# A decoder layer on eight cores: scores from four 32-row strips of one bank set, and a new order of the cross-attention's steps

## The chip, the cores and the metric

The kernel runs on all 8 cores of one Trainium2 chip (two dies of four cores). Each core runs the same program. The metric is the device time in microseconds of the slowest core, as the median over runs. TensorE (PE) multiplies, VectorE (DVE) does reductions and elementwise work, ScalarE (ACT) does activations and copies, GpSimd (POOL) does elementwise work on on-chip memory only, and SyncE (SP) starts the DMAs.

## The reference

Batch 2, 512 tokens, 128 channels. Three parts follow one another, each with a residual and a layer norm behind it:

```
x = layernorm(x + mamba(x))                       # in-projection, causal conv, selective scan over 16 states, out-projection
x = layernorm(x + cross_attention(x, ctx, mask))  # 16 heads of 8 channels, 77 context tokens
x = layernorm(x + ffn(x))                         # routed 8-expert self-attention, then an 8-expert MoE

# cross_attention
wq = heads(x @ Wq); wk = heads(ctx @ Wk); wv = heads(ctx @ Wv)
scores = einsum('bhqd,bhkd->bhqk', wq, wk) / sqrt(8)
scores = scores - (1 - mask) * 1e9 - causal * 1e9
out = softmax(scores) @ wv
```

## The kernel before

**Split.** Core `4b + own` computes output rows `128*own` to `128*own + 127` of batch `b`. All four cores of a batch repeat the scan, the cross-attention and the keys and values for all 512 tokens; only the last part is for the core's own 128 tokens. Every instruction stands in an order written out by hand, one list for each engine; semaphores are the only links between the lists.

**Scan.** 16 units (`UNITS`): 2 halves of 256 tokens (`hf`) by 8 pairs of states. For a unit, TensorE spreads B and C over the partitions (`spread_b`, `spread_c`), VectorE forms the input and runs the scan (`scan_input`, `scan`), ScalarE computes the decays and copies C, GpSimd multiplies states by C (`products`), and TensorE sums the products into y (`add_states`, the last three of them behind the loop). VectorE does extra steps at fixed units: `gated` (y times gate), `mixer_residual`, `x1_norm`.

**Cross-attention.** The stage works on four blocks of 128 tokens, `i` = 0 to 3. The sixteen heads are laid side by side: `k_diag` is [128 channels, 16 heads x 77 keys = 1232 columns] (`FLAT`), zero outside a head's own 8 channels. Before the change `key_scores` multiplies Wq into `k_diag` once, in units 3 to 5 of the scan, so that a block's scores are x1T times the result. Per block:

- `x_scores(i)` (PE): 1232 f32 columns in three matmuls of 512, 512 and 208, each followed by a bf16 one that adds the mask. Banks 0 to 2 for even blocks, 3 to 5 for odd ones (`x_bank`).
- `x_max(i)`, `x_subtract(i)` (DVE): 1232 columns each; block 0 first adds a causal table.
- `x_exp(i)` (ACT), `x_transposes(i)` (PE, ten transposes back into the block's own banks), `x_take(i)` (ACT, two copies to on-chip memory), `x_values(i)` (PE, ten matmuls with 27 columns), `x_finish(i)` (DVE: divide, add residual; three small instructions).
- After blocks 1 and 3: `x2_stats`, `x2_norm` (DVE), then `n_transposes`, `logits` (PE) and the router's gates (DVE).

`fill(name, bank)` issues `FILL[name]` bf16 matmuls of 512 columns whose result nobody reads. Names in rows: `soft` holds the transposed weights, `late` the masked scores of block 0, `xp` the scores less their maximum, `x` stands for x1 too.

Of the kernel before, what the change touches and what calls it, by code (L numbers as in the profile page):

```python
# [23 lines left out]
P = 128  # L24
# [18 lines left out]
HC = 3  # L43
E = 8
# [23 lines left out]
FILL = {"query0": 0, "T0": 0, "T1": 0, "T2": 2, "T3": 4, "V0": 0, "V1": 0, "V2": 2, "V3": 4, "S2": 0, "S3": 0, "parts0": 4, "norm0": 3, "norm1": 2, "weigh0": 2, "weigh1": 2, "exp": 6, "apT": 2, "weighted": 2, "norm2": 10, "n2T": 2, "gelu": 4}  # L68
# [34 lines left out]
def decoder_layer(nc, a, out):  # L103
    with ExitStack() as ctx:
# [73 lines left out]
        late = sb("late", [P, FLAT + 4 * T + 4 * E * P])  # L178
# [7 lines left out]
        x1T = sb("x1T", [P, HALVES, TH])  # L186

# [11 lines left out]
        mask_parts = sb("mask_parts", [96, FLAT], BF16)  # L199
# [61 lines left out]
        xs_masked, ap_, akT = after_scan(FLAT), after_scan(T), after_scan(T)  # L261
# [37 lines left out]
        WQK = 7  # L299
# [10 lines left out]
        def spread_bank(g):  # L310
# [15 lines left out]
            "wout_psum", "dve_chain", "var_ready", "rstd_ready", "resid_ready", "x1_ready", "x1T_psum", "x1T_ready", "wqk_psum", "wqk_ready",  # L326
# [14 lines left out]
        def _(sp):  # L341
# [27 lines left out]
            sp.wait_ge(s["fills_ready"], 6)  # L369
            for part in range(0, 96, 32):  # L370
                sp.dma_start(mask_parts[part:part + 1, :].rearrange("p (h t) -> p h t", h=NH),
                             mask_small[part:part + 1, :].unsqueeze(1).to_broadcast([1, NH, S2])
                             ).then_inc(s["masks_ready"], 16)
# [6 lines left out]
        def _(pe):  # L380
# [86 lines left out]
            pe.wait_ge(s["fills_ready"], 6)  # L467
# [107 lines left out]
            for u in range(UNITS):  # L575
# [10 lines left out]
                if u in (3, 4, 5):  # L586
                    key_scores(u - 3)
# [8 lines left out]
            def x_scores(i):  # L596
                hf, k = divmod(i, KH)
                if i >= 2:

                    pe.wait_ge(s["xpT_ready"], i - 1)  # L600
                    fill(f"S{i}", x_bank(i))
                else:

                    pe.wait_ge(s["scan_done" if i else "dbu_done"], UNITS)
                    pe.wait_ge(s["crep_ready"], UNITS)
                pe.wait_ge(s["x1T_ready"], hf + 1)
                pe.wait_ge(s["wqk_ready"], -(-FLAT // 512))
                for c in range(0, FLAT, 512):
                    w = min(512, FLAT - c)
                    at = x_bank(i) + c // 512  # L610
                    pe.matmul(ps[:, at, 0:w], x1T[:, hf, P * k:P * k + P], k_diag[:, c:c + w], start=True, stop=False)  # L611
                    mm = pe.matmul(ps[:, at, 0:w], ones_bf[0:96], mask_parts[:, c:c + w], start=False, stop=True)
                mm.then_inc(s["xs_psum"], 1)

            def x_transposes(i):

                pe.wait_ge(s["xsub_done"], i + 1)
                fill(f"T{i}", x_bank(i))
                pe.wait_ge(s["xexp_done"], i + 1)
                for j in range(CH):  # L620
                    rows = chunk(j)[1]
                    tr = pe.transpose(ps[0:rows, x_bank(i) + j // 4, P * (j % 4):P * (j % 4) + P],  # L622
                                      xp[:, i % 2, P * j:P * j + rows], ident)
# [1006 lines left out]
```

## Time and profile before

| | us |
|---|---|
| median of 3 runs | 187.38 |
| lowest, highest | 187.18, 201.56 |
| the profiled execution | 187.53 |
| its span (slowest core, 6) | 185.7 |
| spans of the eight cores | 179.8 to 185.7 |
| PE, DVE, ACT, POOL busy on core 6 | 156.1, 124.1, 68.7, 68.2 |

The profiled execution takes 187.53 us, of which 185.7 us lie between the first and the last instruction of core 6 and 1.8 us around them. The rows below are of core 6 where no other core is named. A busy PE is not PE at its peak: its clock has two levels, 2.4 GHz (granted clock 1.00) and 1.2 GHz (0.50).

### The profile page before, as it was taken

Reading aid. Unit: us, or ns where it says so; the run is one execution under the profiler, and the core shown is the slowest. Engines: PE = TensorE matmul, PEld = TensorE weight load, DVE = VectorE, ACT = ScalarE, POOL = GpSimd, SP = SyncE. Lnnn points to the kernel's source line nnn. Section 1 sums busy time; section 2 is a strip of 40 time slices with the busy share of each in tenths; the row PEclk is TensorE's granted clock in tenths of the full one; section 3 lists DMA queues with packets and bytes.
Section 4 is the critical chain, followed back from the end, with each engine's and each line's share of the span. In section 5 each row is a group of like instructions: output and inputs, shape, how many; then the busy total and the mean of one; then the engine's idle time right before and its main releaser. Section 6 shows DMA issues by size and latency. Waiting matters only on the chain.

```text
span 185.7 us, 2275 instructions; the slowest of 8 cores (179.8 to 185.7 us)
## 1 busy us (share of the span) xinstructions
PE 156.1 (84%) x790; PEld 102.2 (55%) x790; DVE 124.1 (67%) x222; ACT 68.7 (37%) x151; POOL 68.2 (37%) x65
## 2 busy tenths in 40 slices
PE   6999892966997676897399989898999999989960
PEld 5788681322452232573144686586548878936650
DVE  0273799999899989999989763855724636024273
ACT  2032678581498644534200550273020032142210
POOL 3037005999564666537550010141057200000231
PEclk9999999696699889969759999999655899999996
DMA  3999910000000000000000000000000000000000
GB/s 58 271 262 285 287 49 0 0 2 2 4 0 0 0 0 0 0 2 0 0 4 0 0 0 0 5 0 0 0 0 4 0 0 0 0 4 0 0 0 16
DMA packets 9517, 5.82 MB, mean 31 GB/s; under 512 B 840, under 2 KB 9173, under 8 KB 9506
## 3 DMA queue, kind: packets, MB, share of 16 engines
q1 hardware_dynamic: 9506, 5.68, 11.7%
q8 instruction: 6, 0.10, 0.2%
q14 instruction: 5, 0.04, 0.1%
HBM read 5.60 MB, written 0.07 MB: 31 GB/s over the span
## 4 chain that ended last, share of the span: by engine, by line
PE 54%; DVE 18%; ACT 9%; POOL 8%; issue 7%; DMA 2%; DVEq 0%; POOLq 0%; SPq 0%; ACTq 0%
DVE states L969 7%; PE ps L512 6%; PE ps L639 5%; PE ps L722 5%; PE ps L611 5%; PE ps L729 4%; DVE ps L943 4%; PE ps L410 4%; ACT decay L1312 4%; POOL prod L1497 3%; PE ps L391 3%; PE ps L403 3%; PE ps L622 2%; DMA const<-in_consts 2%; PE ps L713 2%
## 5 line engine op out<-in xcount | busy, mean ns | idle before, releaser
L512 PE MATMUL ps<-prod,const 128*128 128x512 f32 x60 | 34.3, 704 | 4.9 <-POOL prod L1497 4.8
L1497 POOL TENSOR_TENSOR prod<-states,c_rep 128x1024 f32<-128x1024 f32 x10 | 23.5, 2351 | 18.1 <-ACT c_rep L1331 10.4
L1508 POOL TENSOR_TENSOR rstd<-var_eps,minus_half 128x2 f32<-128x2 f32 (+1 forms) x6 | 3.9, 656 | 64.6 <-DVE var_eps L1001 64.6
L969 DVE TENSOR_TENSOR_SCAN states<-decay,ps 128x1024 f32<-128x1024 f32 x11 | 25.1, 2286 | 1.4 <-DVE ps L951 1.0
L512 PEld LDWEIGHTS ps<-prod,const 128*128 128x128 f32 x60 | 12.6, 223 | 18.3 <-issue 11.5
L943 DVE TENSOR_TENSOR ps<-du,ps 128x1024 f32<-128x1024 f32 x16 | 19.6, 1228 | 1.0
L1312 ACT ACTIVATE decay<-delta,neg_a 128x255 f32<-128x255 f32 x44 | 18.6, 496 | 1.0 <-DVE delta L899 1.0
L391 PE MATMUL ps<-pick_bf,ident_bf 128*128 128x512 bf16 x51 | 15.2, 418 | 0.0
L1497 POOL TENSOR_TENSOR prod<-states,xT 128x1024 f32<-128x1024 f32 x5 | 11.7, 2347 | 7.3 <-DVE states L969 5.4
L611 PE MATMUL ps<-k_diag,x1T 128*128 128x512 f32 (+1 forms) x24 | 12.6, 616 | 1.7 <-ACT c_rep L1331 1.0
L489 PE MATMUL ps<-bc_parts,sel 96*128 96x256 bf16 x32 | 6.6, 289 | 8.1 <-DVE ps L943 8.1
L489 PEld LDWEIGHTS ps<-bc_parts,sel 96*128 96x128 bf16 x32 | 2.7, 101 | 19.1 <-issue 19.0
L969 DVE TENSOR_TENSOR_SCAN states<-early,ps 128x1024 f32<-128x1024 f32 x5 | 11.4, 2287 | 1.3 <-ACT carry L1324 0.7
L1368 ACT ACTIVATE xp<-xp 128x1232 f32<-128x1232 f32 x4 | 4.9, 1230 | 19.8 <-DVE xp L1081 19.8
L639 PEld LDWEIGHTS ps<-v_diag,soft 128*128 128x128 f32 (+1 forms) x80 | 9.5, 196 | 1.7 <-ACT soft L1381 1.6
L639 PE MATMUL ps<-v_diag,soft 128*128 128x27 f32 (+1 forms) x80 | 9.8, 275 | 0.6 <-ACT soft L1381 0.5
L722 PE MATMUL ps<-prod,w_k 128*128 128x256 f32 x32 | 10.3, 449 | 0.0
L1331 ACT ACTIVATE c_rep<-ps 128x512 f32<-128x512 f32 x11 | 6.5, 594 | 9.9 <-PE ps L500 9.9
L729 PEld LDWEIGHTS ps<-w_v,prod 128*128 128x128 f32 x64 | 9.3, 209 | 0.5
L729 PE MATMUL ps<-w_v,prod 128*128 128x128 f32 x64 | 9.3, 293 | 0.0
L1186 DVE TENSOR_TENSOR prod<-nT,ps 128x512 f32<-128x512 f32 x8 | 5.4, 683 | 5.5 <-PE ps L713 5.5
L611 PEld LDWEIGHTS ps<-k_diag,x1T 128*128 128x128 f32 x24 | 5.1, 227 | 6.3 <-issue 6.0
(226 smaller groups left out, 283.7 us busy)
## 6 DMA issues: line engine op xcount, KB each, us to landing
w<-in_L_ffn_w SPq DMA_DIRECT2D x2, 512.0 KB, 7.2
early<-in_L_attn_conv_k SPq DMA_DIRECT2D x1, 512.0 KB, 5.5
w_k<-in_L_ffn_k_proj SPq DMA_DIRECT2D x1, 512.0 KB, 7.0
w_v<-in_L_ffn_v_proj SPq DMA_DIRECT2D x1, 512.0 KB, 8.3
w_q<-in_L_ffn_q_proj SPq DMA_DIRECT2D x1, 512.0 KB, 9.2
w_o<-in_L_ffn_o_proj SPq DMA_DIRECT2D x1, 512.0 KB, 7.8
xp<-in_consts SPq DMA_DIRECT2D x1, 385.0 KB
const<-in_consts SPq DMA_DIRECT2D x1, 258.0 KB, 5.4
```

Source lines behind the costliest of these rows:

```text
L391: pe.matmul(bank(at), ident_bf[:], pick_bf[:].rearrange("p k t -> p (k t)"), start=True, stop=True)
L410: mm = pe.matmul(ps[:, conv_bank(hf, g), 0:TH], conv_k[:, t, P * g:P * g + P], xsT[:, g, TH * hf + t:TH * hf + t + TH], start=(t == 0), st ...
L489: mm = pe.matmul(ps[:, u % 2, TH * i:TH * (i + 1)], sel32[:, 2 * m + i, :], bc_parts[:, hf, :], start=True, stop=True)
L512: mm = pe.matmul(bank(y_bank(hf)), ident, products_of[u][:, HV * i:HV * (i + 1), :], start=(m == 0 and i == 0), stop=(m == PAIRS - 1 and i ...
L611: pe.matmul(ps[:, at, 0:w], x1T[:, hf, P * k:P * k + P], k_diag[:, c:c + w], start=True, stop=False)
L639: mm = pe.matmul(ps[:, XAV, HD1 * h0:HD1 * (h0 + HC)], xpT[i % 2][0:rows, j, :], v_diag[0:rows, j, :], start=(j == 0), stop=True, skip_gro ...
L722: mk = pe.matmul(ps[:, K_BANKS[hf], 0:TH], w_k[:, e, :], xe[:, g % 4, i, :], start=(e == 0), stop=(e == E - 1), skip_group_check=True)
L729: mv_ = pe.matmul(ps[:, V_BANKS[hf], P * k:P * (k + 1)], xe[:, g % 4, i, P * k:P * k + P], w_v[:, e, :], start=(e == 0 and k == 0), stop=( ...
L943: dve.tensor_tensor(d_bu.rearrange("p (n h) t -> p n h t", n=2), du[:, hf].unsqueeze(1).to_broadcast([P, 2, HV, TH]), halves_of(u % 2).uns ...
L969: dve.tensor_tensor_scan(states[:, u % 2].rearrange("p q t -> p (q t)"), decay[u % 3].rearrange("p q t -> p (q t)"), d_bu.rearrange("p q t ...
L1312: act.activation(decay[u % 3][:, q, 1:], delta[:, hf, h, 1:], ACT.Exp, scale=neg_a[:, h, n:n + 1]).then_inc(s["decay_ready"], 1)
L1497: pool.tensor_tensor(products_of[u].rearrange("p (n h) t -> p n h t", n=2), states[:, u % 2].rearrange("p (n h) t -> p n h t", n=2), c_rep ...
```

## The change

- **Query instead of keys.** `key_scores` (three matmuls) and its three ScalarE copies go. In their place `x_query(hf)` computes the query of a half (one matmul of 256 columns) and `query_take(hf)` copies it to `qT` on ScalarE, between `x1_transposes` and the scores.
- **Four strips.** Heads 4g to 4g+3 lie in rows 32g to 32g+31, so the scores of strip g are a matmul over 32 rows with 308 columns, into bank g. Four of these are followed by four mask matmuls over 3 rows each. The mask rows are made by 12 DMAs in place of 3, and the memset of the mask buffer goes.
- **One set of banks.** All blocks use banks 0 to 3 for scores. The transposes go to banks 4 and 5 and the upper half of bank 7. `x_scores(i)` waits for `x_subtract(i-1)`; `x_transposes(i)` waits until block i-1's copies and its `x_finish` are done. `x_take` is three copies (256, 512, 512 columns), and `x_values` may begin after two.
- **Order.** On TensorE `x_scores(1)` moves behind `project_out(1)`, `x_scores(2)` ahead of `x_values(0)`, `n_transposes(0)` behind `x_values(2)`, `logits(0)` behind `x_transposes(3)`; the fills V2 (two) and V3 (four) go. On VectorE `mixer_residual(0)` and `x1_norm(0)` come one unit earlier, `gated(1)` ahead of `x_subtract(0)`, and the router column `simn` goes to GpSimd, behind unit 0's products.

```diff
@@ PE
-            def key_scores(c):
...
-                pe.matmul(ps[:, WQK, 0:w], wq[:], k_diag[:, 512 * c:512 * c + w], start=True, stop=True).then_inc(s["wqk_psum"], 1)
+            def x_query(hf):
+
+                pe.wait_ge(s["x1T_ready"], hf + 1)
+                pe.matmul(ps[:, out_bank(hf), 0:TH], wq[:], x1T[:, hf, :], start=True, stop=True).then_inc(s["q_psum"], 1)
...
             def x_scores(i):
                 hf, k = divmod(i, KH)
...
+                if i:
+
+                    pe.wait_ge(s["xsub_done"], i)
...
+                pe.wait_ge(s["qT_ready"], hf + 1)
+                for g in range(GROUPS):
+                    rows = slice(ROWS * g, ROWS * (g + 1))
+                    pe.matmul(ps[:, g, 0:GW], qT[rows, hf, P * k:P * k + P], k_diag[rows, GW * g:GW * (g + 1)],
+                              start=True, stop=False)
+                for g in range(GROUPS):
+                    mm = pe.matmul(ps[:, g, 0:GW], ones_bf[ROWS * g:ROWS * g + 3, :], mask_parts[ROWS * g:ROWS * g + 3, :],
+                                   start=False, stop=True)
                 mm.then_inc(s["xs_psum"], 1)
 
             def x_transposes(i):
 
-                pe.wait_ge(s["xsub_done"], i + 1)
-                fill(f"T{i}", x_bank(i))
+                if i:
+                    pe.wait_ge(s["xpT_ready"], 3 * i)
+                    pe.wait_ge(s["x2p_ready"], i)
+                else:
+                    pe.wait_ge(s["scan_done"], UNITS)
+                    pe.wait_ge(s["g_ready"], HALVES)
+                fill(f"T{i}", XT_BANK)
                 pe.wait_ge(s["xexp_done"], i + 1)
@@ DVE, the scan loop and behind it
-                if u == PAIRS + 4:
+                if u == PAIRS + 3:
                     mixer_residual(0)
-                if u == PAIRS + 6:
+                if u == PAIRS + 5:
                     x1_norm(0)
@@ ACT
-                if u in (5, 6, 7):
-                    key_take(u - 5)
+            query_take(0)
@@ POOL, behind the products of unit 0
+                pool.wait_ge(s["simrn_ready"], 1)
+                pool.tensor_tensor(simn[:], sim, sim_rn[:], ALU.mult).then_inc(s["simn_ready"], 1)
```

TensorE's list at the second, third and fourth blocks, before (L611 and L612 are scores and mask, L622 transposes, L639 values, L550 x1's transposes, L391 fills, L652 `n_transposes`):

```order
L622 MATMUL ps<-const,xp 80x128
L639 MATMUL ps<-v_diag,soft 128x27 x10
L550 MATMUL ps<-const,x 128x128 x2
L611 MATMUL ps<-k_diag,x1T 128x512
L612 MATMUL ps<-mask_parts,ones_bf 128x512
L611 MATMUL ps<-k_diag,x1T 128x512
L612 MATMUL ps<-mask_parts,ones_bf 128x512
L611 MATMUL ps<-k_diag,x1T 128x208
L612 MATMUL ps<-mask_parts,ones_bf 128x208
L639 MATMUL ps<-v_diag,soft 128x27 x10
```

The same stretch of TensorE's list now (L608 and L611 are scores and mask, L628 transposes, L645 values, L557 x1's transposes, L563 the query):

```order
L557 MATMUL ps<-const,x 128x128 x2
L563 MATMUL ps<-x1T,x_wq 128x256
L608 MATMUL ps<-k_diag,qT 128x308 x4
L611 MATMUL ps<-mask_parts,ones_bf 128x308 x4
L645 MATMUL ps<-v_diag,soft 128x27 x10
L628 MATMUL ps<-const,xp 128x128 x9
L628 MATMUL ps<-const,xp 80x128
L645 MATMUL ps<-v_diag,soft 128x27 x10
L608 MATMUL ps<-k_diag,qT 128x308 x4
L611 MATMUL ps<-mask_parts,ones_bf 128x308 x4
```

The third block's scores now stand ahead of the first block's values, and the second block's transposes behind them; between the two runs of values there are ten transposes where six score and mask matmuls of up to 512 columns stood.

VectorE's list from the end of the scan to the first block's finish, before (L1073 causal add, L1074 maximum, L1081 subtract, L979 `gated`, L1019 the residual):

```order
L1029 TENSOR_TENSOR v_diag<-ps,const 128x30x8
L1036 TENSOR_TENSOR simn<-small,sim_rn 128x16
L1038 TENSOR_SCALAR gate_s<-gate_s 128x16
L1039 RECIPROCAL gates<-gate_s 128x16
L1073 TENSOR_TENSOR late<-ps,const 128x1232
L1074 TENSOR_REDUCE xs_max<-late 128x16
L1081 TENSOR_TENSOR xp<-late,xs_max 128x1232
L1074 TENSOR_REDUCE xs_max<-ps 128x16
L1081 TENSOR_TENSOR xp<-ps,xs_max 128x1232
L979 TENSOR_TENSOR gT<-zT,ps 128x512
L1019 TENSOR_TENSOR ps<-x,ps 128x256
```

And now (L1068 causal add, L1070 maximum, L1078 subtract, L986 `gated`, L1026 the residual, L1014 `x1_norm`):

```order
L1068 TENSOR_TENSOR ps<-ps,const 128x4x308
L1070 TENSOR_REDUCE xs_max<-ps 128x16
L1036 TENSOR_TENSOR v_diag<-ps,const 128x30x8
L986 TENSOR_TENSOR gT<-zT,ps 128x512
L1078 TENSOR_TENSOR xp<-ps,xs_max 128x1232
L1026 TENSOR_TENSOR ps<-x,ps 128x256
L996 BN_STATS stats<-ps 128x6 x2
L999 BN_AGGR mv<-stats 128x2 x2
L1008 TENSOR_SCALAR var_eps<-mv 128x2
L1070 TENSOR_REDUCE xs_max<-ps 128x16
L1014 TENSOR_SCALAR x<-ps,mv,rstd 128x128 x2
L1078 TENSOR_TENSOR xp<-ps,xs_max 128x1232
```

The gate, and with it the residual of the second half, moves ahead of three of the five passes over 1232 columns that stood before it.

## Rows read from the trace of the kernel before

**Rows 1.** The page: the chain that ended last, by engine.
```profile
PE 54%; DVE 18%; ACT 9%; POOL 8%; issue 7%; DMA 2%; DVEq 0%; POOLq 0%; SPq 0%; ACTq 0%
```

**Rows 2.** Spans and mean granted TensorE clock of two cores.
```profile
core 3: 180.9 us, clock 0.929
...
core 6: 185.7 us, clock 0.891
```

**Rows 3.** Core 6, timeline in the scan: start, us, engine, line, operation [idle before].
```profile
21.34 1.83 SPq L371 DMA_DIRECT2D mask_parts<-mask_small  x3
...
32.32 2.93 POOL L1487 TENSOR_TENSOR sim_rn<-sim_ss,minus_half 128x16 f32<-128x16 f32 x1
...
43.38 3.78 PE L512 MATMUL ps<-prod,const 128*128 128x512 f32 x4 [2.90 <-POOL prod L1497]
...
48.88 2.29 DVE L969 TENSOR_TENSOR_SCAN states<-early,ps 128x1024 f32<-128x1024 f32 x1 [0.67 <-ACT carry L1324]
...
57.64 0.22 POOL L1546 TENSOR_TENSOR carried<-carry,first_decay 128x16 f32<-128x16 f32 x1 [0.19 <-ACT first_decay L1318]
```

**Rows 4.** Core 6, timeline from the scan's end to the second half's gate.
```profile
91.76 2.29 DVE L969 TENSOR_TENSOR_SCAN states<-decay,ps 128x1024 f32<-128x1024 f32 x1 [0.20 <-DVE ps L951]
...
92.19 2.04 PE L611 MATMUL ps<-k_diag,x1T 128*128 128x512 f32 x2 [1.00 <-ACT c_rep L1331]
...
97.61 1.44 DVE L1073 TENSOR_TENSOR late<-ps,const 128x1232 f32<-128x1232 f32 x1 [0.74 <-PE ps L612]
...
100.03 3.62 PE L512 MATMUL ps<-prod,const 128*128 128x512 f32 x8
...
105.40 0.69 DVE L979 TENSOR_TENSOR gT<-zT,ps 128x512 f32<-128x512 f32 x1 [0.58 <-PE ps L512]
```

**Rows 5.** Core 6, timeline of the blocks.
```profile
107.19 1.25 PE L622 MATMUL ps<-const,xp 128*128 128x128 f32 x10
...
108.48 1.13 ACT L1379 ACTIVATE soft<-ps 128x1152 f32<-128x1152 f32 x1 [0.69 <-PE ps L622]
...
110.90 0.38 ACT L1335 ACTIVATE x1T<-ps 128x256 f32<-128x256 f32 x1 [1.13 <-PE ps L550]
...
111.25 0.29 DVE L1091 TENSOR_TENSOR x2p<-xav,x 128x128 f32<-128x128 f32 x1
...
111.59 1.10 PE L611 MATMUL ps<-k_diag,x1T 128*128 128x512 f32 x2 [0.72 <-ACT x1T L1335]
...
114.17 2.31 PEld L639 LDWEIGHTS ps<-v_diag,soft 128*128 128x128 f32 x20
...
126.22 0.16 DVE L1111 TENSOR_SCALAR g_ss<-ps 128x2 f32<-128x2 f32 x1 [3.07 <-PE ps L664]
...
129.70 0.17 DVE L1135 SCALAR_TENSOR_TENSOR g_open<-g_l,g_ex 128x16 f32<-128x16 f32 x1 [1.08 <-ACT g_ex L1393]
```

**Rows 6.** Stretches: busy time of PE, PEld, DVE, ACT, POOL, granted clock; core 6.
```profile
90.50:97.40 6.90, 5.90 (x13) 2.61 (x12) 6.10 (x7) 0.98 (x2) 3.87 (x2) 0.51 0.01 2
105.40:110.40 5.00, 5.00 (x48) 5.00 (x46) 2.75 (x9) 3.27 (x5) 0.70 (x1) 1.00 0.00 0
...
131.50:145.20 13.70, 13.14 (x46) 8.15 (x46) 6.21 (x24) 1.57 (x4) 7.31 (x12) 0.50 0.01 1
```

**Rows 7.** The same view of core 3.
```profile
132.00:146.00 14.00, 12.50 (x78) 9.12 (x76) 8.61 (x33) 2.33 (x6) 7.43 (x12) 1.00 0.00 1
```

**Rows 8.** Core 0: a stretch, and ten transposes in the timeline.
```profile
123.70:127.10 3.40, 3.40 (x15) 2.26 (x12) 1.37 (x6) 1.27 (x3) 0.13 (x1) 0.51 0.00 0
...
123.55 2.25 PE L622 MATMUL ps<-const,xp 128*128 128x128 f32 x10
```

**Rows 9.** First instruction of `x_finish`, four blocks: first and last start; cores 6, 3, 0.
```profile
L1088 DVE RECIPROCAL xrec<-ps x4: 249/257/258, 110.6 to 132.3; 128x16 f32<-128x16 f32 x4
...
L1088 DVE RECIPROCAL xrec<-ps x4: 247/257/257, 110.6 to 132.0; 128x16 f32<-128x16 f32 x4
...
L1088 DVE RECIPROCAL xrec<-ps x4: 247/256/258, 107.3 to 129.6; 128x16 f32<-128x16 f32 x4
```

More of the change, by code:

```diff
@@ L43 @@
 HC = 3
+GROUPS = 4
+ROWS = P // GROUPS
+GH = NH // GROUPS
+GW = GH * S2
 E = 8
@@ L368, in _ @@
             sp.wait_ge(s["masksmall_ready"], 1)
[L369 to L373, printed above, removed]
+            for part in range(3):
+                for g in range(GROUPS):
+                    row = ROWS * g + part
+                    sp.dma_start(mask_parts[row:row + 1, :].rearrange("p (h t) -> p h t", h=GH),
+                                 mask_small[32 * part:32 * part + 1, :].unsqueeze(1).to_broadcast([1, GH, S2])
+                                 ).then_inc(s["masks_ready"], 16)
             sp.wait_ge(s["x3_ready"], 1)
@@ L621, in x_transposes @@
                     rows = chunk(j)[1]
[L622 to L623 removed]
+                    at, col = (XT_BANK + j // 4, P * (j % 4)) if j < 8 else (XAV, TH + P * (j - 8))
+                    tr = pe.transpose(ps[0:rows, at, col:col + P], xp[:, i % 2, P * j:P * j + rows], ident)
                 tr.then_inc(s["xpT_psum"], 1)
@@ L634, in x_values @@
                     pe.wait_ge(s["vone_ready"], 1)
-                fill(f"V{i}", XAV)
-                pe.wait_ge(s["xpT_ready"], i + 1)
-                for j in range(CH):
+                for n, j in enumerate([8, 9] + list(range(8))):
+                    if n in (0, 6):
+                        pe.wait_ge(s["xpT_ready"], 3 * i + (3 if n else 2))
                     h0, rows = chunk(j)
                     mm = pe.matmul(ps[:, XAV, HD1 * h0:HD1 * (h0 + HC)], xpT[i % 2][0:rows, j, :],
-                                   v_diag[0:rows, j, :], start=(j == 0), stop=True, skip_group_check=True)
+                                   v_diag[0:rows, j, :], start=(n == 0), stop=True, skip_group_check=True)
                 mm.then_inc(s["xav_psum"], 1)
             def n_transposes(hf):
-                pe.wait_ge(s["x1T_ready"], HALVES)
+                pe.wait_ge(s["qT_ready"], HALVES)
                 if hf:
@@ L1155, in _ @@
             x_max(0)
+            context_values()
+            gated(1)
             x_subtract(0)
+            mixer_residual(1)
             x_max(1)
+            x1_norm(1)
             x_subtract(1)
-            gated(1)
-            mixer_residual(1)
-            x1_norm(1)
+            router_gates()
+            x_max(2)
             x_finish(0)
-            x_max(2)
+            x_subtract(2)
             x_finish(1)
-            x_subtract(2)
             x2_stats(0)
```

114 lines of the change are left out of this document (46 added, 68 removed).

## The prediction

> **What bounds the kernel now.** I read the chain first: TensorE has 54% of it, VectorE 18% [rows 1]. Then the cores: core 3 ends at 180.9 us with a mean clock of 0.929, core 6 at 185.7 with 0.891 [rows 2], so it matters where the clock is low, and the slowest core is asked. Then the timeline of core 6, in the two places that the change touches. In the scan VectorE goes from unit to unit without a wait of note; the longest stall that the removed work could touch is 0.67 us [rows 3]. From the scan's end at 94.05 (91.76 + 2.29) the chain is in the cross-attention: scores at the low clock, the sums, the gate at 105.40, and four blocks whose `x_finish` steps start at 110.6 (first) and 132.3 (last) [rows 4, 9]. There almost every step is on the path in turn; TensorE, ScalarE and VectorE hand a block round, and TensorE fills the gaps with the other blocks' scores. Last come the stretches: the clock is low from 90.5 to 97.4 and from 131.5 to 145.2 [rows 6].
>
> **The scan.** Three matmuls (the full 512-column shape costs about 1.1 us at the full clock [rows 5]) and three ScalarE copies leave. They lie beside VectorE's work; only the stall ahead of unit 5 (0.67 us) [rows 3] could shrink. Against that `simn` goes to GpSimd behind the first root, where GpSimd is the late one (TensorE waits 2.90 us for its products before 43.38 [rows 3]). The nearest row for a 128x16 multiply is 0.22 us, with its own wait 0.3; the high bound is the 2.93 us of the root beside it, which is a power and not a multiply [rows 3]. I take 0.3, so the scan ends where it did: 0, bounds -0.7 and +2.6. The 12 mask DMAs at 1.83/3 = 0.6 us each end their issue near 21.3 + 7.3 = 28.6 us [rows 3], 60 us before their first reader; nothing but the output is queued behind them on SP. The memset that leaves was hidden under the loads. `mixer_residual(0)` and `x1_norm(0)` keep their work; one unit earlier lets TensorE transpose x1, spread the last C and make the query before the last scan. The query (half a 512-column matmul, 0.5 us) and its copy (0.38 us [rows 5]) of the first half are therefore covered; the cover would fail only if the norm came 2 us later.
>
> **Price of a block's scores.** Before, at the full clock: 114.17 - 111.59, with the last matmul some 2.8 us, at the low clock 97.6 - 92.2 = 5.4 [rows 4, 5]. The trace has no 32-row strips. High bound: the strips run one after another and the columns are the same 1232, so 2.8. Low bound: they run wholly beside each other, 308/1232 of it, 0.7. Between lies the loading of weights: twenty loads for the values take 2.31 us, 0.115 each [rows 5]; eight of them for four f32 strips are 0.92, with the last strip's columns and masks 1.3. I take 1.3 (2.6 at the low clock), since the short values matmuls also go at the pace of their loads.
>
> Here a rule bears on it. "TensorE: Matmul & The Clock Gate" of the Trainium skill (Part 3: Packing small matmuls) has strips of different row groups run concurrently, 3.07 times faster for four strips of 32 rows with 512 columns; no run here shows it yet. By it a block would take 2.8/3.07 = 0.9, and the sum below would be about 1.2 us shorter over three blocks. "TensorEngine Tiling (Array Packing)" (Tiling Modes, Key Properties) adds that a change of mode drains the engine, which every switch between strips and whole-array work here would pay.
>
> **From the scan's end to the gate.** `x_scores(0)` may start at about 91.4 (VectorE's last input is done just ahead of the scan at 91.76 [rows 4]) and takes 2.6 at the low clock: 94.0. The sums of unit 13 take 3.4 to 3.8 at the low clock (row at 43.38 [rows 3]), those of 14 and 15 1.8 each (3.62/2 [rows 4]): 97.4, 99.1, 100.8. The gate starts at 100.9 and not at 105.40 [rows 4]. VectorE has by then added, taken one maximum (2 x 1.44 [rows 4]) and idled; `simn` is gone from its list. But one maximum and two subtracts that stood ahead of the gate now stand behind it.
>
> **From the gate to the first values.** Before, gate to copy of x1's second half is 110.90 - 105.40 = 5.5 us [rows 4, 5]. VectorE was busy for 2.8 of the first 5.0 us [rows 6]; the 2.2 us of waiting, for TensorE and for GpSimd's root, now cover most of one subtract and one maximum, 2 x 1.44 = 2.9: 100.9 + 5.5 + 0.7 = 107.1. Behind it come what the change adds to this path: copy 0.38, query 0.5, its copy 0.38 and hand-offs: 108.5. `x_scores(2)` 1.3, values 2.3, so the first finish starts at 112.2, against 110.6 [rows 9].
>
> **The blocks.** A block's ring has transposes 1.25, copies (1.13 + 0.26 before; 1.4 for three), values 2.3, finish 111.25 + 0.29 - 110.63 = 0.9 [rows 5, 9]. With one bank set `x_transposes(i)` waits for finish i-1, so the rings stand one behind another; only the overlap of values with the third copy (0.5) comes back. Second finish: 112.2 + 0.9 + 1.2 + 1.4 + 2.3 - 0.5 = 117.5. Then scores(3) 1.3 ahead of T2 (0.43 of fill, 1.2), copies, values: 123.6. On ScalarE the third exp and on TensorE three fills, then T3 behind four fills (finish 0.9 + 0.86 + 1.2), logits 1.1: the gate length reads at 127.7 against 126.22 [rows 5], since `logits(0)` stands behind T3. The router's steps lose their 1.08 us wait for the exponential [rows 5]; the last finish starts at 132.2 against 132.3 [rows 9]. At a full clock the stage is **even**: 4.5 us won at the gate, lost again in the serial rings.
>
> **The clock.** That sum holds the clock at 1.00 from 97.4 to 131.5. The rows say how near it is: core 0 falls to 0.50 from 123.7 to 127.1, in the midst of this stage, and core 6 falls at 131.5, behind the fourth block's values [rows 6, 8]. After the change TensorE's wide work in the stage shrinks: three sets of scores from 2.8 to 1.3, six fills less, and longer waits between the short values (about 1.3 us before T1 and as much before the second values). A stretch from 108 to 112 then holds values, a wait and little else. So I expect the clock to fall in the stage on most cores, and surely on the slowest, and to come back only when transposes and the seven fills of blocks 2 and 3 stand close, near 120 to 126. Price of low clock: from the last finish to the end core 3, at the full clock, takes 180.9 - 132.0 = 48.9, core 6 185.7 - 132.3 = 53.4, with 13.7 us at the low level: 4.5/13.7 = 0.33 us per us [rows 2, 6, 7, 9]. Core 0's four finishes span 22.3 against core 3's 21.4 for 3.4 us low, 0.26 [rows 8, 9]. Ten us low, 0.3 each: +3.0.
>
> **Sum.** Scan 0, stage 0, clock +3.0, on the profiled execution's 187.53, which stands 0.15 above the median of 187.38: **190.5 us**.
>
> **Rivals.**
> 1. *The low clock holds through the stage* (slower): from the first values to the last fills TensorE runs at half speed. Three runs of values 2 us more each, T1 to T3 one each (2.25 against 1.25 [rows 5, 8]), fills and scores 4: +13 on TensorE, 0.5 of it on the path: +6.5, less with the late stretch shortened: 193 to 197, mid 195. It decides against 2% once the clock is low for more than 3.75/0.33 = 11 us. For it: the rings have no wide work. Against: on core 0 it came back after one stretch.
> 2. *The clock stays up*: the sum without its last term, 186.5 to 188.5. For it: core 3 keeps 1.00 from 132.0 to 146.0, where core 6 does not [rows 6, 7], so what is just enough differs little from what is not.
> 3. *Gain*: TensorE's clock comes back before the sums rather than at 97.4, the gate stands at 98.4, and strips cost 0.7: -2.5 and -1.5: 183.5, with the late stretch shortened 182. Against: TensorE waits as long before the scores as it did.
> 4. *The strips don't run beside each other* (the change doesn't do what it says): 1.5 us more for scores(1) in part, (2) and (3), +3.5, but then more columns hold the clock: 191.5.
>
> **How the numbers follow.** Forecast (a fall of 6 to 14 us, 189 to 192.5) 0.45; rival 1 0.17; rival 2 0.15; rival 3 0.13; rival 4 0.10. A change of 2% (3.75 us, the bounds 183.6 and 191.1) is about what a measurement of this kernel can tell from none. Faster 0.09 (of rival 3); slower 0.17 + 0.17 of the forecast + 0.07 of rival 4 = 0.41; within 0.50. Range 184.5 to 196: it leaves out most of rival 3 and the end of rival 1.
>
> **What would show it.** The gate's start (100.9 for 105.4); a block's scores on TensorE 1.3 at the full clock; the first finish 1.6 us later and the last one even in a core without a fall; granted clock 0.50 for some 10 us between the first and the last finish. I am wrong if the clock stays up, if VectorE's passes over four banks cost more than 1.44, or if a strip's switch stalls TensorE.

## The result and the profile after

The changed kernel takes 195.32 us (median of 4 runs, 194.97 to 196.66) against 187.47 us for the kernel before beside it: a ratio of 1.044, 95% interval 1.0385 to 1.0496. It is slower by 7.9 us. One execution of the kernel before, of 201.56 us, was in a slower state of the chip and is left out of the ratio. The profiled execution takes 195.1 us, and its slowest core is core 1 with a span of 193.2 us; the other cores end at 190.1 to 192.4.

The mean granted clock of the slowest core, and the chain of work that ended last (answers to [rows 1, 2]):

```profile
core 1: 193.2 us, clock 0.838
```
```profile
PE 50%; DVE 21%; issue 9%; POOL 8%; ACT 6%; DMA 3%; SPq 1%; POOLq 0%; DVEq 0%; ACTq 0%
```

The clock was 0.891 on the slowest core before. First the timeline of core 1 from the last scan to the second half's gate, answering to [rows 4]:

```profile
92.27 2.29 DVE L976 TENSOR_TENSOR_SCAN states<-decay,ps 128x1024 f32<-128x1024 f32 x1 [0.20 <-ACT decay L1312]
...
94.01 0.80 PE L608 MATMUL ps<-k_diag,qT 32*128 32x308 f32 x8 [0.57 <-ACT qT L1339]
94.61 0.34 PE L611 MATMUL ps<-mask_parts,ones_bf 3*128 3x308 bf16 x4
94.88 3.70 PE L519 MATMUL ps<-prod,const 128*128 128x512 f32 x8
...
100.33 0.69 DVE L986 TENSOR_TENSOR gT<-zT,ps 128x512 f32<-128x512 f32 x1 [2.10 <-PE ps L519]
```

The gate stands 8.1 us behind the last scan's start, where it stood 13.6 behind it (105.40 - 91.76 [rows 4]). Four strips of scores take 0.80 us together, and no gap shows at the switch back: the masks start at 94.61, the whole-row sums at 94.88. So the front part of the change works. Now the blocks on TensorE, answering to [rows 5]:

```profile
108.92 3.25 PE L645 MATMUL ps<-v_diag,soft 128*128 128x27 f32 x20
113.22 2.37 PE L628 MATMUL ps<-const,xp 128*128 128x128 f32 x10 [1.05 <-issue]
116.64 4.44 PE L645 MATMUL ps<-v_diag,soft 128*128 128x27 f32 x20 [1.05 <-ACT soft L1379]
121.00 1.41 PE L608 MATMUL ps<-k_diag,qT 32*128 32x308 f32 x8
...
126.82 4.44 PE L645 MATMUL ps<-v_diag,soft 128*128 128x27 f32 x20 [1.05 <-ACT soft L1379]
...
134.33 1.26 PE L628 MATMUL ps<-const,xp 128*128 128x128 f32 x10
...
136.64 2.38 PE L645 MATMUL ps<-v_diag,soft 128*128 128x27 f32 x20 [0.27 <-ACT soft L1379]
```

Read the two shapes that repeat. Values take 4.44 us at 116.64 and 126.82 and 2.38 at 136.64; transposes take 2.37 at 113.22 and 1.26 at 134.33. The same instructions cost twice as much in between, and everything else waits for them. The view by stretches says why (stretch, its length, busy time of PE, PEld, DVE, ACT, POOL, the granted clock); it answers to [rows 6]:

```profile
79.60:89.80 10.20, 10.20 (x35) 7.42 (x35) 9.46 (x9) 2.19 (x5) 2.96 (x2) 0.50 0.00 0
110.30:134.20 23.90, 20.74 (x93) 16.75 (x93) 8.22 (x21) 5.94 (x10) 3.04 (x4) 0.50 0.00 1
141.00:151.20 10.20, 8.82 (x31) 5.60 (x32) 4.91 (x19) 1.57 (x4) 5.44 (x9) 0.50 0.00 0
```

From 110.3 to 134.2 the clock is at its low level, 1.2 GHz, and again from 141.0 to 151.2: 34.1 us of the stage and what follows it, against 13.7 us on core 6 before [rows 6]. At the scan's end it is the other way round: here the clock is back at 89.8, ahead of the last scan, where core 6 before was low from 90.5 to 97.4. The other cores have 30.7 to 37.5 us behind the scan, but in other pieces. Core 0 has 17.0 + 3.5 + 13.6, also 34.1:

```profile
108.60:125.60 17.00, 14.52 (x70) 12.46 (x70) 7.66 (x18) 2.48 (x5) 2.53 (x4) 0.50 0.01 1
129.00:132.50 3.50, 3.50 (x12) 1.89 (x11) 0.84 (x3) 0.98 (x2) 0.00 (x0) 0.51 0.00 0
135.90:149.50 13.60, 12.55 (x45) 8.03 (x45) 7.53 (x34) 1.67 (x5) 5.84 (x9) 0.50 0.00 0
```

The first step of `x_finish` (first and last start), core 1, answers to [rows 9]:

```profile
L1086 DVE RECIPROCAL xrec<-ps x4: 250/258/258, 112.2 to 140.8; 128x16 f32<-128x16 f32 x4
```

From the first to the last it takes 28.6 us, where it was 21.7 [rows 9].

**A second, smaller loss lies in the scan.** From the first to the last scan's start it takes 64.4 to 65.3 us on the eight cores, and 63.3 to 64.1 before. `mixer_residual(0)` stands one unit earlier, and one of its steps, on 2 columns, now falls under a product of GpSimd. VectorE and GpSimd of core 1 after, then the same VectorE step of core 6 before:

```profile
76.96 1.27 DVE L1008 TENSOR_SCALAR var_eps<-mv 128x2 f32<-128x2 f32 x1
...
75.87 2.34 POOL L1498 TENSOR_TENSOR prod<-states,xT 128x1024 f32<-128x1024 f32 x1 [2.06 <-DVE states L976]
```
```profile
81.57 0.17 DVE L1001 TENSOR_SCALAR var_eps<-mv 128x2 f32<-128x2 f32 x1
```

It ends at 76.96 + 1.27 = 78.23, and the product at 75.87 + 2.34 = 78.21. All eight cores show the same 1.27 us and an end 0.02 to 0.03 us behind the product's; before, no GpSimd instruction ran beside the step. "SBUF — State Buffer" of the Trainium skill (SBUF: two separate sides) says that GpSimd and a VectorE instruction in a two-port mode, or with two inputs from on-chip memory, take one shared pair of ports, and that the one which starts first holds it for its whole instruction. The two ends agree with that; that this step ran in such a mode is not shown.

### The profile page after: what moved, and what is told of

Its sections match the earlier page's. It is cut to its first block, busy times and chain, and to the rows that moved or that the text cites. A ratio compares the mean times of both kernels' runs of the same rounds, so it can differ in the third digit from the quotient of the medians.

```text
span 193.2 us, 2290 instructions; the slowest of 8 cores (190.1 to 193.2 us)
## 1 busy us (share of the span) xinstructions
PE 154.7 (80%) x794; PEld 104.3 (54%) x794; DVE 122.2 (63%) x221; ACT 68.2 (35%) x154; POOL 68.9 (36%) x65
## 4 chain that ended last, share of the span: by engine, by line
PE 50%; DVE 21%; issue 9%; POOL 8%; ACT 6%; DMA 3%; SPq 1%; POOLq 0%; DVEq 0%; ACTq 0%
PE ps L519 7%; DVE states L976 7%; PE ps L645 6%; PE ps L729 5%; DVE ps L950 4%; PE ps L736 4%; PE ps L628 4%; PE ps L417 4%; DMA x<-in_x 3%; POOL prod L1498 3%; PE ps L398 3%; PE ps L536 2%; ACT decay L1312 2%; PE ps L608 2%; POOL sim_rn L1486 1%
## 5 line engine op out<-in xcount | busy, mean ns | idle before, releaser
L519 PE MATMUL ps<-prod,const 128*128 128x512 f32 x60 | 35.9, 733 | 5.6 <-POOL prod L1498 5.5
L645 PE MATMUL ps<-v_diag,soft 128*128 128x27 f32 (+1 forms) x80 | 14.5, 345 | 2.4 <-ACT soft L1379 2.4
L645 PEld LDWEIGHTS ps<-v_diag,soft 128*128 128x128 f32 (+1 forms) x80 | 14.1, 275 | 3.6 <-issue 3.6
L398 PE MATMUL ps<-pick_bf,ident_bf 128*128 128x512 bf16 x45 | 14.5, 447 | 0.0
L729 PE MATMUL ps<-prod,w_k 128*128 128x256 f32 x32 | 9.8, 432 | 0.0
L1086 DVE RECIPROCAL xrec<-ps 128x16 f32<-128x16 f32 x4 | 1.0, 256 | 13.4 <-PE ps L645 13.4
L1312 ACT ACTIVATE early<-delta,neg_a 128x255 f32<-128x255 f32 x20 | 8.5, 498 | 0.0
L628 PE MATMUL ps<-const,xp 128*128 128x128 f32 (+1 forms) x40 | 7.2, 348 | 1.5 <-issue 1.1
```

What stands on the lines that cost most here:

```text
L398: pe.matmul(bank(at), ident_bf[:], pick_bf[:].rearrange("p k t -> p (k t)"), start=True, stop=True)
L519: mm = pe.matmul(bank(y_bank(hf)), ident, products_of[u][:, HV * i:HV * (i + 1), :], start=(m == 0 and i == 0), stop=(m == PAIRS - 1 and i ...
L628: tr = pe.transpose(ps[0:rows, at, col:col + P], xp[:, i % 2, P * j:P * j + rows], ident)
L645: mm = pe.matmul(ps[:, XAV, HD1 * h0:HD1 * (h0 + HC)], xpT[i % 2][0:rows, j, :], v_diag[0:rows, j, :], start=(n == 0), stop=True, skip_gro ...
L729: mk = pe.matmul(ps[:, K_BANKS[hf], 0:TH], w_k[:, e, :], xe[:, g % 4, i, :], start=(e == 0), stop=(e == E - 1), skip_group_check=True)
L1312: act.activation(decay[u % 3][:, q, 1:], delta[:, hf, h, 1:], ACT.Exp, scale=neg_a[:, h, n:n + 1]).then_inc(s["decay_ready"], 1)
```

## The experiments

Kernels that ran together share one chip and its runs of the kernel before (189.3 us beside the first seven, 187.5 to 187.9 beside the later ones), so ratios are compared, within a group above all. A **fill** is a bf16 matmul of 512 columns that nobody reads. A core is called clean below when its clock stays at 1.00 from the gate to behind the last block. Two theories: **clock** (the slower level costs the whole loss) and **rings** (one set of banks, blocks one behind another, and the new order cost it). Number 5 gave no time.

### Fills in the waits, whole rows, order back, and fills out of the kernel before

**1.** 15 fills where TensorE waits in the stage of the changed kernel.

```diff
+WAIT_T = (0, 5, 0, 0)     # ahead of x_transposes(i)'s waits
+WAIT_V = (0, 4, 4, 2)     # ahead of x_values(i)'s waits
```


> The changed kernel with 15 fills more (bf16 matmuls of 512 columns that nobody reads), placed only where TensorE waits in the stage: five ahead of the second block's transposes' waits, and 0, 4, 4 and 2 ahead of the values' waits of blocks 0 to 3. Theory (the clock costs it): the stretch at 0.50 between 107 and 125 us goes on most cores or shrinks below 5 us, values read 2.3 to 2.4 us again and not 4.4, the last finish starts near 132 and not 141, and the time is 187 to 190. Rival (the serial rings of the one bank set and the new order cost it): fills shorten no ring, values may be faster, but the last finish stays at 138 or later, and the time is 194 to 197.

Measured: 192.94 us, ratio 1.0204 (1.0137 to 1.0271). The slowest core's stretches:

```profile
112.60:119.50 6.90, 6.90 (x27) 4.70 (x27) 2.19 (x4) 1.22 (x3) 0.00 (x0) 0.51 0.00 0
122.90:126.30 3.40, 3.32 (x13) 2.55 (x14) 3.32 (x10) 0.14 (x1) 2.16 (x3) 0.50 0.01 2
139.90:150.20 10.30, 8.86 (x30) 6.47 (x31) 4.01 (x12) 1.20 (x3) 7.11 (x12) 0.50 0.00 0
```

Work was added and it got faster than the changed kernel's 1.044; that speaks for the clock. But 20.6 us are still low on this core, and the ratio is above the clock theory's range (190 us at the most, 1.013 of the first chip's 187.5) and below its rival's (194 us and more, 1.035).

**2.** The strips' scores over all 128 rows.

```diff
-                    pe.matmul(ps[:, g, 0:GW], qT[rows, hf, P * k:P * k + P], k_diag[rows, GW * g:GW * (g + 1)],
+                    pe.matmul(ps[:, g, 0:GW], qT[:, hf, P * k:P * k + P], k_diag[:, GW * g:GW * (g + 1)],
```


> The changed kernel with each strip's scores as a matmul over all 128 rows (rows of other heads are zero in the keys, so the sums are the same): the four no longer run beside each other. All else as in the changed kernel. By the busy rows this puts some 1.9 us more on TensorE for every block. Rival (TensorE's path): 2 to 4 us slower than the changed kernel, 197 to 199. Theory (clock): the added columns hold the clock up for part of the stage and give back what they take, 190 to 195; at the least it is not slower.

Measured: 201.88 us, ratio 1.0659 (1.0572 to 1.0746). The rival was right: slower than the changed kernel, and by a little more than its 2 to 4 us (1.0659 - 1.042 of 187.5 is 4.5). Scores on core 3, then two stretches of core 0:

```profile
111.94 2.31 PE L607 MATMUL ps<-k_diag,qT 128*128 128x308 f32 x8 [0.56 <-ACT qT L1338]
```
```profile
92.10:119.40 27.30, 22.48 (x106) 13.50 (x105) 17.21 (x26) 7.57 (x15) 6.69 (x4) 1.00 0.00 1
119.40:129.60 10.20, 9.15 (x35) 7.68 (x34) 2.63 (x10) 2.48 (x4) 1.02 (x2) 0.50 0.00 1
```

The clock stays up longer (to 119.4 on core 0, and four cores are low for 20.5 us behind the scan where the changed kernel has 30.7 to 37.5) and falls all the same about the second block's transposes. But the wider matmuls take more than that gives back. In this order they are on the path, and the strips are a real saving: 2.31 us against 0.80, a factor of 2.9. "TensorE: Matmul & The Clock Gate" of the Trainium skill (Part 3: Packing small matmuls) has 3.07 for four strips of 512 columns; the run agrees nearly.

**3.** The first block's values and finish ahead of the third block's scores and maximum again.

```diff
-            x_scores(2)
             x_values(0)
+            x_scores(2)
 # VectorE: x_finish(0) ahead of x_max(2)
```


> The changed kernel with one part of its order undone: the first block's values stand ahead of the third block's scores again on TensorE, and the first finish ahead of the third maximum on VectorE. Theory (clock): this moves little, 194 to 196.5, since the same work is issued and the clock falls as before. Rival (the third block's scores ahead of the values is what costs): 189 to 192.

Measured: 193.96 us, ratio 1.0233 (1.0098 to 1.0369). The clock theory's 194 us and more, on the first chip's 187.5, is a ratio of 1.035 and up; this is below it and at the rival's upper end. But the interval is wide, and the cores fall in different patterns (23.9 us in one piece from 109.7 on core 3, several short ones on core 5), 20.5 to 34.1 us in all behind the scan where the changed kernel has 30.7 to 37.5. So the order may have gained by itself or through the clock. Open until run 10.

**4.** The kernel before without the stage's 15 fills.

```diff
-"T2": 2, "T3": 4, ... "V2": 2, "V3": 4, ... "norm0": 3
+"T2": 0, "T3": 0, ... "V2": 0, "V3": 0, ... "norm0": 0
```


> The kernel before with the fills of the cross-attention stage left out (T2 two, T3 four, V2 two, V3 four, norm0 three: 15 in all), banks, order and whole-row scores unchanged. Theory (the stage stands just above what keeps the clock): the clock falls in the stage on most cores and the time is 191 to 196. Rival (fills only take time): 186 to 188, at most as before.

Measured: 192.63 us, ratio 1.0169 (1.0034 to 1.0303). The clock theory's 191 us and more is 1.019 and up on the first chip's 187.5, so the ratio lies just below its range and above the rival's (188 us at the most, 1.003). All eight cores are low for 20.5 to 24 us in one piece, from 123 to 129.5 on; before, none was for more than 13.7. On core 0:

```profile
126.00:149.90 23.90, 21.65 (x86) 16.56 (x87) 9.45 (x41) 3.73 (x9) 7.60 (x12) 0.50 0.00 0
```

Banks and order are those of before, work is only taken out, and it gets slower: the old stage kept its clock with little to spare.

### The dose, and fills for the kernel before

**6.** The kernel before with 12 more fills about and behind the fourth block.

```diff
-"V3": 4, ... "parts0": 4, "norm0": 3, "norm1": 2, "weigh0": 2
+"V3": 6, ... "parts0": 8, "norm0": 5, "norm1": 4, "weigh0": 4
```


> The kernel before with more fills about the fourth block and behind it: V3 4 to 6, norm0 3 to 5, parts0 4 to 8, norm1 2 to 4, weigh0 2 to 4 (12 more). Theory (clock): the fall at 131.5 to 145 on its slowest cores goes and with it up to 4 us: 0.98 to 0.99 of the kernel before. Rival (the added fills stand on the path): 1.00 to 1.02.

Measured: 186.02 us, ratio 0.9755 (0.969 to 0.9819); the same kernel gave, in two later groups, 0.9858 (0.9788 to 0.9929) and 0.9878 (0.9796 to 0.996). It beats both kernels; whether by 2% the intervals leave open. The fall of 10 to 14 us behind the fourth block, which three cores had before, is on no core of run 6.

**7.** The changed kernel with only the six fills back that it lost (two ahead of the third values, four ahead of the fourth), and **8.** the changed kernel unaltered.

```diff
+WAIT_V = (0, 0, 2, 4)
```


> The changed kernel with only the six fills put back that the change took out (two ahead of the third values, four ahead of the fourth). Theory (clock, set by the thin stretch between the first and the second values): the fall at 107 to 125 stays, the last finish comes at most 1 us earlier, 1.03 to 1.045 of the kernel before. Rival (the missing six fills are the cause): 1.00 to 1.015.

> The changed kernel unaltered, as a reference on the same chip as the other three: 1.035 to 1.05 of the kernel before by both theories.

Measured: 1.0271 (1.0236 to 1.0306) for run 7, 1.042 (1.0373 to 1.0467) for run 8. So the six missing fills alone are worth 1.5%, more than my theory allowed and less than the rival's. The last finish came 1.5 us earlier behind the last scan in the mean of the cores, not 1; the end, 1.1. The first fall stays: 17.1 us from 108.9 on core 0.

**12.** The changed kernel with more fills about and behind the fourth block only (norm0, parts0, norm1, weigh0 as in run 6).

> The changed kernel with the fills raised only about and behind the fourth block: norm0 3 to 5, parts0 4 to 8, norm1 2 to 4, weigh0 2 to 4 (10 more); nothing ahead of the third values. Clock theory: the fall at 107 to 125 stays, the one at 136 to 150 shrinks from 10 to 14 us to 5 or less: 1.02 to 1.03 of before, 1 to 2% under the changed kernel. Rival (the late stretch follows from the stage and isn't a cost of its own): 1.035 to 1.045.

Measured: 197.6 us, ratio 1.0559 (1.0457 to 1.0662). Both theories missed: it is at best as fast as the changed kernel (1.042 and 1.044, on other chips, with intervals that just meet this one). On core 7 the late stretch is still there, but later than the changed kernel's 135.6 to 149.2:

```profile
143.30:153.50 10.20, 10.20 (x33) 7.10 (x34) 3.74 (x13) 1.20 (x3) 6.09 (x10) 0.50 0.00 0
```

Four cores have such a stretch of 10.2 us (0, 1, 4 and 7) and take 100.9 to 101.9 us from the last scan to the end. On the other four it is gone or 3.4 us long, and they take 96.1 to 98.3, against 98.5 to 100.9 in the changed kernel. So the fills lift the late stretch on half of the cores, and the other four are slower than without them; the slowest core sets the time. The first fall, from 106 to 112 on, stays on all eight.

### The clock held up: what the stage itself costs

**9.** Run 1 with fills in the other waits too. They are 18 more (2 + 2 + 4 + 2 + 4 + 2 + 2), where the expectation says 16.

```diff
-WAIT_V = (0, 4, 4, 2)
+WAIT_V = (2, 4, 4, 6)
-"T0": 0, ... "parts0": 4, "norm0": 3, "norm1": 2, "weigh0": 2
+"T0": 2, ... "parts0": 8, "norm0": 5, "norm1": 4, "weigh0": 4
```


> The first fill kernel with 16 fills more: two ahead of the first block's transposes, two ahead of the first values, six in place of two ahead of the fourth values, norm0 3 to 5, parts0 4 to 8, norm1 2 to 4, weigh0 2 to 4. Theory (the clock is all that the change loses): with the clock at 1.00 for nearly all of 100 to 150, the first finish starts near 112.5 and the last at 133 to 134, and the time is that of the kernel before, 1.00 +- 0.007. Rival (the serial rings cost by themselves): clock up and the time 1.01 to 1.02, with the last finish at 135 or later on cores that show no fall.

**10.** The same with the order of run 3, and the two fills of the first values moved ahead of the first transposes.

> The kernel with the most fills, with the first block's values ahead of the third block's scores again and the first finish ahead of the third maximum (two fills moved from ahead of the first values to ahead of the first transposes). If the new order costs by itself, as the 1.9% between the values-first kernel and the changed one suggest: 1 to 2% below the same kernel in the new order. If it only shifted where the clock falls: within 0.7% of it.

Measured: run 9 0.9915 (0.9881 to 0.9949), run 10 0.9914 (0.9876 to 0.9953). With its 33 extra fills the changed kernel comes from 1.042 to even with the kernel before or a little below (run 17, the same kernel again, has 0.9962 with 1 inside its interval), and the order makes no difference to the time, which speaks for the clock in run 3 too. It changes where the clock falls: all eight cores of run 10 are low for 3.4 to 10.2 us in the stage, where run 9 has five clean ones. Core 0 of run 9, its span, last scan, finishes, and a stretch:

```profile
core 0: 181.0 us, clock 0.953
```
```profile
93.09 2.29 DVE L983 TENSOR_TENSOR_SCAN states<-decay,ps 128x1024 f32<-128x1024 f32 x1 [0.20 <-DVE ps L965]
```
```profile
L1093 DVE RECIPROCAL xrec<-ps x4: 249/258/258, 111.2 to 131.5; 128x16 f32<-128x16 f32 x4
```
```profile
88.80:177.40 88.60, 78.98 (x517) 55.02 (x515) 51.07 (x139) 25.17 (x50) 21.62 (x24) 1.00 0.00 1
```

The clock is 1.00 from 88.8 to 177.4, and the finishes span 20.3 us, where the kernel before took 21.4 on its core 3, which had no fall among the blocks: the rings theory falls. Five of the eight cores look like this. The other three fell early (core 3: 106.5 to 116.7 at 0.50) and end at 183.4 to 184.9; they set the time.

**13.** Four more fills about that early wait, **14.** the kernel before with late fills and the early gate alone, filled too, and **15.** the kernel of run 6 again, on one chip. **11.** was run 14 without its five extra fills.

```diff
 # run 11 against run 6, TensorE (VectorE: gated(1), mixer_residual(1) ahead of x_max(1); ScalarE: x_take(0), x1T_take(1) ahead of x_exp(1))
             x_scores(0)
-            x_scores(1)
             add_states(UNITS - 3)
             add_states(UNITS - 2)
             add_states(UNITS - 1)
-            x_transposes(0)
             project_out(1)
+            x_scores(1)
+            x_transposes(0)
+            x1_transposes(1)
+            x_values(0)
             x_transposes(1)
-            x_values(0)
-            x1_transposes(1)
```
```diff
 # run 13 against run 9
-"T0": 2      WAIT_V = (2, 4, 4, 6)
+"T0": 5      WAIT_V = (3, 4, 4, 6)
 # run 14 against run 11
-"T0": 0, "V0": 0
+"T0": 3, "V0": 2
```


> The kernel before with the late fills (0.9755 of before) and the early gate of the change alone: the second block's scores behind the out-projection, gate and residual of the second half ahead of the second maximum, first copies ahead of the second exponential; whole-row scores, two sets of banks. If the early gate is worth what it showed (about 4.5 us earlier) and the wide scores hold the clock: 0.955 to 0.97 of before. If the second block's ring then ends last, or the clock falls in the longer wait: 0.975 to 0.99.

> The changed kernel with the most fills and four more about the wait for x1's second half: T0 2 to 5, ahead of the first values 2 to 3. If the falls at 106 to 117 on three cores are the last clock loss: no core falls between 100 and 150, and 0.97 to 0.985 of before. If the stage is even with the old one at a held clock, it ties within 0.7% with the kernel before with late fills beside it; if the serial rings cost by themselves, it stays 1 to 2% above that.

> The kernel before with late fills and the early gate, and fills where it fell at 110 to 117: T0 0 to 3, V0 0 to 2. If only that fall kept it at 1.012: no core falls between 100 and 150, 0.96 to 0.975 of before. If the early gate gives nothing to the end: the same as the kernel with late fills alone, 0.975 to 0.985.

> The kernel before with late fills, unaltered, on the same chip as the two: 0.97 to 0.985 of before.

Measured: run 11 1.0116 (1.0058 to 1.0173; forecast 0.955 to 0.99), run 13 1.0125 (1.0056 to 1.0194), run 14 0.9989 (0.994 to 1.0038), run 15 0.9858 (0.9788 to 0.9929).

Run 13 missed all its expectations: it is slower than run 9, and three of its cores fall as three did there. The five fills ahead of the first transposes hold back that block's copies on ScalarE, and x1's copy stands behind them in ScalarE's list. TensorE, core 0 of run 9, then core 7 of run 13:

```profile
106.28 0.70 PE L565 MATMUL ps<-x1T,x_wq 128*128 128x256 f32 x2 [0.53 <-ACT x1T L1342]
```
```profile
105.00 1.25 PE L400 MATMUL ps<-pick_bf,ident_bf 128*128 128x512 bf16 x5
...
109.07 0.70 PE L565 MATMUL ps<-x1T,x_wq 128*128 128x256 f32 x2 [1.17 <-ACT x1T L1342]
```

The wait for `x1T` grew from 0.53 to 1.17 us. That is 0.65 us of the 2 that the clean cores lose (89.8 to 90.0 us from the last scan to the end, 87.9 in run 9). The rest lies ahead of the added fills: the gate stands 7.8 to 8.1 us behind the last scan on them and 6.8 in run 9, with a low stretch at the scan's end of 10.2 us and not 6.8. So it is not shown that the added fills cost the whole 2%.

The early gate gives nothing to the kernel before; runs 11 and 14 missed both their expectations. Run 11 falls at 110 to 118 on three cores. In run 14, where no core falls there, the gate stands 9.9 us behind the last scan on core 2, where run 15 has 12.1 to 13.7, but the first finish comes 20.0 behind it where it was 17.3 to 18.9: the second block's scores and x1's step now stand ahead of the first values.

A core without a fall among the blocks can now be compared between the two designs. Core 7 of run 15, low only from 92.1 to 95.5:

```profile
core 7: 180.5 us, clock 0.963
```
```profile
91.83 2.29 DVE L969 TENSOR_TENSOR_SCAN states<-decay,ps 128x1024 f32<-128x1024 f32 x1 [0.20 <-DVE ps L951]
```
```profile
95.60:177.30 81.70, 75.38 (x469) 54.48 (x467) 46.15 (x134) 21.22 (x37) 15.68 (x22) 1.00 0.00 1
```

From the last scan's start to the end it takes 180.5 - 91.83 = 88.7 us; the changed kernel with fills takes 181.0 - 93.09 = 87.9. But core 7 of run 15 has 3.4 us at the low level in that time and core 0 of run 9 has none, so the 0.8 us between them is not the stage's alone. Its scan is 1.1 us longer. Run 16, below, has the like case.

### The scan's 1.1 us

**16.** Run 9 with `mixer_residual(0)` back in its old unit, beside **17.** run 9 and **18.** run 6 again.

```diff
-                if u == PAIRS + 3:
+                if u == PAIRS + 4:
                     mixer_residual(0)
```


> The kernel with the most fills, with the first half's residual moved back to the unit where the kernel before has it (its norm stays one unit earlier). If its place cost the scan 1.1 us (var_eps 1.27 us there against 0.17): the time from the first scan to the last falls from 64.5 to 63.4 us on the cores and the kernel is 0.4 to 0.8% under the same kernel beside it. If the time goes into a wait elsewhere (the norm now directly behind, waiting for GpSimd's root): no gain, or 1 us slower.

> The kernel with the most fills, unaltered, on the same chip: 0.985 to 1.0 of before, first to last scan 64.5 us.

> The kernel before with late fills, unaltered, on the same chip: 0.975 to 0.985 of before, first to last scan 63.4 us.

Measured: run 16 1.0036 (0.9989 to 1.0083), run 17 0.9962 (0.9908 to 1.0015), run 18 0.9878 (0.9796 to 0.996). The scan gets its time back, 63.3 to 63.7 us on all cores, and the step its 0.17 us:

```profile
80.84 0.17 DVE L1015 TENSOR_SCALAR var_eps<-mv 128x2 f32<-128x2 f32 x1
```

But the kernel is not faster, as the second of its two expectations has it. The low stretch at the scan's end moves with it (80.9 to 87.7 on core 0 of run 17, 90.9 to 94.3 on core 0 of run 16, up to 97.3 on others), so the last sums run slower, and the gate stands 7.8 us behind the last scan in place of 6.8 on the best cores. What the scan won is lost again there. Core 0 of run 16, its span and last scan, and its low stretch:

```profile
core 0: 179.9 us, clock 0.961
```
```profile
91.03 2.29 DVE L983 TENSOR_TENSOR_SCAN states<-decay,ps 128x1024 f32<-128x1024 f32 x1 [0.20 <-DVE ps L965]
```
```profile
90.90:94.30 3.40, 3.40 (x15) 1.53 (x16) 3.27 (x2) 0.00 (x0) 1.72 (x2) 0.51 0.00 0
```

This is the like case to core 7 of run 15: scan 63.4 us in both, 3.4 us low at the scan's end in both, no fall behind it. From the last scan to the end it takes 179.9 - 91.03 = 88.9 us, and core 7 of run 15 takes 88.7. So the two designs are **even**, within 0.3 us, where the clock is alike.

## Why the prediction was wrong, step by step

- **The gate** (forecast 9.1 us behind the last scan, before 13.6): 8.1 on core 1, 6.8 on the other seven. The order gave what was forecast, but a condition was wrong: I had the clock low until 97.4, and it was back at 89.8. Where it is low that long, in run 16 (core 3: 90.5 to 97.3), the gate stands 9.2 us behind. The first half of rival 3, the clock back ahead of the sums, came true. Core 3 of run 16, its low stretch, last scan and gate:

```profile
90.50:97.30 6.80, 6.32 (x18) 2.89 (x19) 5.82 (x6) 0.00 (x0) 3.71 (x2) 0.50 0.00 0
```
```profile
91.17 2.29 DVE L983 TENSOR_TENSOR_SCAN states<-decay,ps 128x1024 f32<-128x1024 f32 x1 [0.20 <-DVE ps L965]
...
100.37 0.69 DVE L993 TENSOR_TENSOR gT<-zT,ps 128x512 f32<-128x512 f32 x1 [3.78 <-PE ps L521]
```

- **Price of a block's scores** (1.3 us, bounds 0.7 to 2.8): 102.42 to 103.36, 0.94. The term was 0.4 too high. The estimate of 0.9 from "TensorE: Matmul & The Clock Gate" of the Trainium skill (Part 3: Packing small matmuls) agrees with it.
- **First finish** (112.2): 112.2, in part by luck. From the gate to it 11.3 us were forecast, and run 9's core 0 has 11.3 (111.2 - 99.9). Core 1 has 11.9, since its first values run into the fall (3.25 us at 108.92 in place of 2.3), and that made up for its gate of 100.33 in place of 100.9.
- **The stage at a full clock** ("even", last finish at 132.2, 20.0 us behind the first): run 9's clean cores have 20.3 us. From the last scan to the end like cores take 88.9 us in the new design (run 16) and 88.7 in the old one (run 15). Right.
- **The scan** (0, bounds -0.7 and +2.6): about +1.1 us. A miss inside its bounds: I looked at `simn` and the memset, and never at which VectorE step the moved residual would put under a product of GpSimd.
- **The clock term** (10 us low, 0.3 each, +3.0): this is the step that failed. From the first to the last finish 20.0 us and these 3.0 were forecast, 23.0; core 1 took 28.6. Its clock was low for 23.9 us, from 110.3 to 134.2, and not 10. From the last scan to the end it takes 193.2 - 92.27 = 100.9 us, 13.0 more than a clean core's 87.9, for 34.1 us at the low level: 0.38 each. (1.3 of the 13.0 stand ahead of the gate, 8.1 against 6.8.) Core 6 before took 93.9, 4.8 more than core 3's 89.1, for 13.7. So the term measures 13.0 - 4.8 = +8.2 us for 20.4 us more at the low level: twice the length, and about a third more for each us.

The sum can be read from the rows directly, core 1 after against core 6 before: the last scan starts 0.5 us later; from there to the first finish +1.1 (19.9 against 18.8; forecast +1.6); from the first to the last finish +6.9 (28.6 against 21.7; forecast +1.3, that is 23.0); from the last finish to the end -1.0 (52.4 against 53.4). Together 7.5 us, which is the difference of the spans, 193.2 - 185.7, and nearly all of it lies between the finishes.

Why the length was wrong: I let the clock come back at 120 to 126, with the transposes and fills of the later blocks. It did on seven cores (125.6 on core 0), after 17.1 us and not 10, and fell again for 3.4 us or more at 127 to 130. On the slowest core it came back at 134.2 only. Behind the fourth block it fell on all eight cores, for 10 to 14 us, where before three cores had such a fall (4, 5 and 6). For the slowest core that adds nothing, as I had it: 10.2 us, and 13.7 on core 6 before. So rival 1, with its mid of 195 and its +6.5 in the stage, is what happened; I gave it 0.17. The rows that should have moved it up were in front of me: core 0 falls in the midst of the old stage and core 6 at its end [rows 6, 8], so the old stage had little to spare, and the change takes fills and wide scores out and adds waits. I even wrote so, and then bounded the fall by where the next fills stand. Runs 4 and 7 show both sides of that: 15 fills fewer cost the old kernel 1.7%, six fills back give the new one 1.5%.

The range held the time (196.0 at its upper end), and the likeliest case (189 to 192.5) did not.

**What stays open.** What starts the fall at 106 to 117 on three cores of run 9 and not on the other five, at the same instructions, no run tells. Nor does one tell why the low stretch at the scan's end lasts 6.8 us on some cores and 10.2 on others; in the changed order the gate goes with it (6.8 and 7.5 to 8.1 us behind the last scan in runs 9, 13 and 17).

## What to carry to other kernels

Where TensorE's clock hangs on fills, a faster matmul is not a gain until the time it frees is filled or used: take work out of such a stage and put the fills back in the same edit, then compare designs on cores whose clock did not fall. Put a fill where the engine waits anyway, and ahead of the first fall too (fills about the last block alone gained the changed kernel nothing, run 12), and check that no queue behind it (here ScalarE's copies) is pushed back. Two designs are compared fairly only where the clock is low at the same places: 3.4 us of low clock at the scan's end was enough to make one of them look 0.8 us better. When a step is moved to another slot, look at what the neighbouring engine does in that slot.

## What the runs showed of the hardware

- A busy TensorE in the records is no sign of a high clock. In the changed kernel's scan TensorE is busy 10.20 of 10.20 us from 79.6 to 89.8 at 0.50, and in run 12 from 143.3 to 153.5 too.
- Four 32-row strips of 308 f32 columns take 0.80 us together at the full clock, the same columns over whole rows 2.31; four masks over 3 rows 0.31.
- A VectorE instruction on 2 columns took 1.27 us in place of 0.17 under a running GpSimd product, and ended with it, on all eight cores. The statistics steps just ahead of it, under the same product, were not slowed (0.49 and 0.25 us; before, 0.50 and 0.25).
